# One group of weight transposes ahead of the first normalised tile, a first FFN piece that starts on half of its input, and weight transposes inside it two by two

## The chip, the cores and the metric

The kernel runs on one core of one Trainium2 chip. The metric is the device time of one execution in microseconds (us); the number compared is the median of the runs. The core has a matrix engine (TensorE: PE in the profile, with PEld for its weight loads), a vector engine (VectorE, DVE), a scalar engine (ScalarE, ACT), GpSimd (POOL), and queues that issue transfers (SyncE's is SP).

## What is computed

```
x = x + tanh(g_xattn) * matmul(fake_quant(layernorm(x)), fake_quant(ctx))   # per batch: 512x1024 by 1024x1024
n = layernorm(x)
base = n @ W_base.T + b_base                                                # 1024 -> 1024
gate = softmax(n @ W_gate.T);  thr = sigmoid(n @ W_thr + b_thr) * 0.125     # 8 experts
w = relu-like selection of (gate - thr), normalised over the experts
moe = sum over experts of w * (n @ A_e.T) @ B_e.T * 2                       # rank 16 each, 8*16 = 128
x = x + tanh(g_ffn) * (base + moe)
```

There are two batches of 512 rows, so eight row tiles of 128 rows, t = 0 to 7. `fake_quant` rounds to 8-bit integers; `layernorm` has no scale or shift.

## The kernel before

Every engine has its program written out by hand, and semaphores tie them together; each engine takes its own instructions in the written order, so a wait holds back all that stands behind it on that engine.

**Attention part.** For a batch, the normalised rows are quantised to small integers in bf16 (`q1`), transposed (`q1T`), and multiplied by the quantised context (`q2`) on TensorE: two halves h of 512 columns, four row tiles m each, eight matmuls of 128x512 per (h, m). VectorE adds each product to `xs` (`add_product(b, h, m)`, line 716, which counts up `x1_part`); corrections by columns are added by VectorE or POOL (lines 725 and 431). For batch 0 the second half runs through `second_half(0, ...)` (line 953), and the first seven groups of weight transposes (`early`) are put in after its row tiles 1 and 2. Behind its row tile 3 comes the stretch that the change touches (lines 1115 to 1119).

**FFN part.** The right-hand side is one array of 1162 columns: the 128 columns of A, nine gate columns and a pad, and the 1024 columns of W_base. Both operands are fp32, split into two parts, a high one (`WTh`, `lnTh`) and a low one (`WTl`, `lnTl`), and a product is the three matmuls high by high, high by low, low by high (lines 1045 to 1047). For row tile t, `combined(t, i)` computes piece i of three (388, 388 and 386 columns; other widths for the last tile) into a bank of PSUM of its own, over k = 0 to 7 slices of the contraction: 24 matmuls. After piece 0 the gates are computed on VectorE and ScalarE from its first columns; `moe` adds the expert part (lines 1069 to 1071).

**Transposes and splits.** Weights come in untransposed. `flip_weight(key)` transposes one group on TensorE: four 128x128 fp32 blocks, half of a 128-row tile of W, into one bank of PSUM. ScalarE then casts the bank to the high part (`split_hi`, line 509) and VectorE subtracts to get the low part (`split_lo`, line 730), which counts up `flip_read` and frees the bank. `flip_ln(t)` does the same with the normalised row tile: it waits for `ln_ready` (ScalarE's `normalise`, line 518) and transposes two groups, ("ln", t, 0) for contraction slices 0 to 3 and ("ln", t, 1) for slices 4 to 7. The list `flips` gives the order in which TensorE makes the groups; the lists on ScalarE (line 575) and VectorE (lines 822 to 832) follow it. A group waits in `flip_bank` until the group that had its bank before has been read.

The groups of `late` are W's tiles 2 to 7 in halves, late[0] to late[11], and then the two groups of B. W's tiles 0 to 3 lie in `ring`, 4 to 7 in `landing`. On TensorE before the change: row tile 3 of the second half, `flip_ln(0)`, late[0], a wait for `x1_part`, late[1], late[2], a wait until ("ln", 0, 1) has been split (line 1134), and `combined(0, 0)`, in which one group of late[3] to late[9] follows each of k = 1 to 7 (lines 1048 to 1051); ahead of the first of them stands a wait for all eight `add_product` of batch 0 (line 1049). Then late[10], late[11], `flip_ln(1)`, pieces 1 and 2. The groups of B follow k = 1 and k = 2 of piece 2. SP loads the context chunks of batch 1 into the slots of `ring` as the transposes of the weights in them are done (line 285), and stores row tiles.

Of the kernel before, what the change touches and what calls it, by code (L numbers as in the profile page):

```python
# [34 lines left out]
def gated_block(nc, x, ctx_in, g_x, g_f, x1_scale, x1_zp, x2_scale, x2_zp,  # L35
# [10 lines left out]
    KH = KT // NH  # L46
# [34 lines left out]
    early = [("A", 0, 0), ("A", 0, 1), ("gates", 0, 0)] + [("W", o, i) for o in range(2) for i in range(NH)]  # L81
    late = [("W", o, i) for o in range(2, O // P) for i in range(NH)] + [("B", 0, 0), ("B", 0, 1)]
    flips = [("q1", t) for t in range(MT)] + [("rows", 0), ("cols", 0, 0), ("cols", 0, 1)] + early
    flips += [("ln", 0, 0), ("ln", 0, 1)] + late[:3]
    for t in range(T):
        if t == A1_AFTER:
            flips += [("cols", 1, 0), ("cols", 1, 1)]
# [11 lines left out]
    for n, key in enumerate(flips):  # L99
        if key in early:  # L100
            i = (5, 0, 7, 6, 5, 0, 6)[early.index(key)]
        elif key == ("rows", 0):
            i = 2
        elif key in late:
            i = (5, 1, 2, 7, 3, 4, 5, 3, 4, 5, 3, 4, 5, 3)[late.index(key)]
        else:
            i = 6 + n_alternate % 2
            n_alternate += 1
        flip_bank_of[key] = i
        before_in_bank[key] = last_in_bank.get(i)  # L110
        last_in_bank[i] = key
# [5 lines left out]
    read_no = {key: n for n, key in enumerate(reads)}  # L117
# [10 lines left out]
    with es:  # L128
# [3 lines left out]
        def sem(name):  # L132
            return es.enter_context(nc.semaphore(name))
# [87 lines left out]
        flip_read = sem("flip_read")  # L221
# [146 lines left out]
        def prod_bank(h, m):  # L368
            return ((3, 4, 5, 0), (1, 2, 3, 4))[h][m]
# [96 lines left out]
        def _(act):  # L466
# [34 lines left out]
            def split_hi(key):  # L501

                act.wait_ge(flipped, flip_no[key] + 1)
                if key[0] == "ln" and key[1] >= 2:
                    act.wait_ge(base_part, NP * (key[1] - 1))
                if key[0] == "hw" and key[1]:
                    act.wait_ge(base_part, NP * key[1])
                src, hi, _ = split_views(key)
                nc.scalar.copy(hi, src).then_inc(flip_hi, 1)  # L509

            def normalise(t):
                if t - NW in by_dma:
                    act.wait_ge(ln_halved, by_dma.index(t - NW) + 1)
                elif t >= NW:
                    act.wait_ge(flipped, flip_no["ln", t - NW, 1] + 1)
                w = work[:, t % NW, :]
                act.wait_ge(coefs[1], t + 1)
                nc.scalar.activation(w, xs[:, t, :], ACT.Identity, bias=cf[:, 1, t, 4:5],  # L518
                                     scale=cf[:, 1, t, 3:4]).then_inc(ln_ready, 1)
# [52 lines left out]
            for key in early:  # L572
                split_hi(key)
            normalise(0)
            for key in [("ln", 0, 0), ("ln", 0, 1)] + late[:7]:
                split_hi(key)
            normalise(1)
            for key in late[7:10]:
# [56 lines left out]
        def _(dve):  # L635
# [74 lines left out]
            def add_product(b, h, m):  # L710
                n = (b * NH + h) * MT + m
                dve.wait_ge(prod_ready, n + 1)
                if h and not b and (b, h, m) not in own_col_adds:
                    dve.wait_ge(cols_added, col_adds.index((b, h, m)) + 1)
                part = xs[:, b * MT + m, h * H:(h + 1) * H]
                nc.vector.scalar_tensor_tensor(out=part, in0=bank[prod_bank(h, m)][:, :], scalar=CA, in1=part,  # L716
                                               op0=ALU.mult, op1=ALU.add).then_inc(x1_part, 1)
# [9 lines left out]
            def split_lo(key):  # L727
                dve.wait_ge(flip_hi, split_no[key] + 1)
                src, hi, lo = split_views(key)
                nc.vector.tensor_tensor(lo, src, hi.bitcast(F32), ALU.subtract).then_inc(flip_read, 1)  # L730
# [91 lines left out]
            for key in early[4:]:  # L822
                split_lo(key)
            add_product(0, 1, 2)
            split_lo(("ln", 0, 0))
            split_lo(("ln", 0, 1))
            add_product(0, 1, 3)
            for key in late[:3]:
                split_lo(key)
            ln_moments(1, 1)  # L830
            for key in late[3:10]:
# [58 lines left out]
        def _(pe):  # L890
# [100 lines left out]
            def flip_weight(key):  # L991
                if key[0] == "gates":
                    flip_gates()
                elif key[0] == "B":
                    flip_B(key[2])
                else:
                    flip_weights(*key)
# [21 lines left out]
            def flip_B(i):  # L1019
                pb = flip_bank(("B", 0, i))  # L1020
                pe.wait_ge(b_regrouped, 1)
                for j in range(4):
                    ins = nc.tensor.transpose(pb[:, j * P:(j + 1) * P], colbc[:, (4 * i + j) * P:(4 * i + j + 1) * P],
                                              idf[:, :])
                ins.then_inc(flipped, 1)

            def flip_ln(t):
                pe.wait_ge(ln_ready, t + 1)
                s = work[:, t % NW, :]
                for i in range(NH):  # L1030
                    pb = flip_bank(("ln", t, i))
                    for k in range(KH):
                        ins = nc.tensor.transpose(pb[:, k * P:(k + 1) * P],  # L1033
                                                  s[:, (i * KH + k) * P:(i * KH + k + 1) * P], idf[:, :])
                    ins.then_inc(flipped, 1)

            def combined(t, i, weights=(), inside=None):

                j = t % 2
                a, b = pieces_of(t)[i]  # L1040
                o = bank[3 * j + i][:, 0:b - a]
                weights = list(weights)
                for k in range(KT):
                    hi, lo = lnTh[:, j, k * P:(k + 1) * P], lnTl[:, j, k * P:(k + 1) * P]
                    mm(o, hi, WTh[:, k, a:b], start=(k == 0), stop=False, skip_group_check=True)  # L1045
                    mm(o, hi, WTl[:, k, a:b], start=False, stop=False, skip_group_check=True)  # L1046
                    ins = mm(o, lo, WTh[:, k, a:b], start=False, stop=(k == KT - 1), skip_group_check=True)  # L1047
                    if weights and k == 1:
                        pe.wait_ge(x1_part, NH * MT)
                    if weights and k:  # L1050
                        flip_weight(weights.pop(0))
                    if inside and k in inside:
                        inside[k]()
                if i == 0:
                    ins.then_inc(g_ready, 1)
# [22 lines left out]
            def flip_early(a, b):  # L1078
                pe.wait_ge(x1_part, MT)
                for key in early[a:b]:  # L1080
                    flip_weight(key)
# [26 lines left out]
            for k2 in range(CPH):  # L1108
                column_step(0, k2)
                if k2 >= 2:  # L1110
                    product_chunk(k2, range(MT))
            pe.wait_ge(row_terms, 1)
            second_half(0, {1: lambda: flip_early(0, 4),
                            2: lambda: flip_early(4, 7)})
            flip_ln(0)
            flip_weight(late[0])
            pe.wait_ge(x1_part, NH * MT - 2)
            flip_weight(late[1])
            flip_weight(late[2])
# [1 line left out]
            for t in range(T):  # L1121
                if t == A1_AFTER:
                    first_half({0: lambda: column_sums(0)})
                    pe.wait_ge(out_part, NP * t)
                    second_half(1, {1: lambda: column_sums(1)})
                    pe.wait_ge(x1_part, 2 * NH * MT - 1)
                if t >= 2:
                    pe.wait_ge(out_part, NP * (t - 1))
                if t == 1:
                    pe.wait_ge(flip_read, read_no[late[-1]] + 1)  # L1130
                if t in by_dma:
                    pe.wait_ge(ln_lo, by_dma.index(t) + 1)
                else:
                    pe.wait_ge(flip_read, read_no["ln", t, 1] + 1)
                combined(t, 0, late[3:10] if t == 0 else ())
                if t == 0:
                    for key in late[10:12]:
                        flip_weight(key)
                if t + 1 < T and t + 1 not in by_dma:
                    flip_ln(t + 1)  # L1140
                if t == 0:
                    pe.wait_ge(flip_read, read_no[late[5]] + 1)
                if t == A1_AFTER:
                    pe.wait_ge(x1_part, 2 * NH * MT)
                combined(t, 1)
                if t == 0:
                    flip_hw(t)
                    pe.wait_ge(flip_read, read_no[late[11]] + 1)
                    combined(t, 2, late[12:])
                else:  # L1150
                    combined(t, 2, inside={1: lambda: flip_hw(t), KT // 2: lambda: moe(t, (0, 1))})
                moe(t, (0, 1, 2) if t == 0 else (2,))
# [25 lines left out]
```

## Time and profile before

| | |
|---|---|
| median of three runs | 183.38 us (182.61, 183.38, 183.68) |
| the profiled execution | 184.68 us |
| its span, first to last instruction | 182.9 us |
| TensorE busy | 173.2 us, 95% of the span |
| VectorE, ScalarE, POOL busy | 63%, 50%, 40% |
| mean granted TensorE clock | 0.990 of full speed |

All times in the rows below are microseconds from the start of the span of that one execution. The profiled execution took 1.78 us more than its span, and 1.30 us more than the median of the runs. "PEld" rows give when TensorE takes up a weight load: they run ahead of the matmul that uses it.

### The profile page before, as it was taken

The page shows a single profiled execution, that of the slowest core. Times are in us where ns is not written, and L with a number is a line of the kernel's source. Part 1 is how long each engine was busy: PE and PEld are TensorE (multiplying, and loading weights), DVE is VectorE, ACT ScalarE, POOL GpSimd, SP SyncE. Part 2 cuts the span into 40 slices and gives each one's busy share as a digit, 9 for nine tenths or more (in the row PEclk, how much of TensorE's full clock was granted, in tenths as well). Part 3 has the DMA queues.
Part 4 walks back from the last instruction along what each step waited for, and adds up shares of the span by engine and source line. Part 5 has one row for each costly group of instructions (what it writes and reads, how often), then busy time and mean ns, then how long its engine had stood idle before and what let it go on. Part 6 is the DMA issues. An engine that isn't in the chain of part 4 may idle for free.

```text
span 182.9 us, 2896 instructions
## 1 busy us (share of the span) xinstructions
PE 173.2 (95%) x1058; PEld 150.6 (82%) x1058; DVE 115.2 (63%) x281; ACT 90.8 (50%) x123; POOL 72.3 (40%) x89
## 2 busy tenths in 40 slices
PE   4669999999999999999999999999999999999993
PEld 4565644768899999999964479999999999999993
DVE  0787886989878988887798654492551351351303
ACT  2179760485796965378710106133790880820300
POOL 3263002870101186286699999036410500500220
PEclk9996999999999999999999999999999999999999
DMA  6999999799430052045232000004407207102003
GB/s 213 332 390 388 383 409 411 243 378 387 154 117 3 30 200 115 4 86 118 87 61 115 0 0 0 4 0 92 138 0 142 91 0 162 69 4 115 2 0 115
DMA packets 19934, 25.39 MB, mean 139 GB/s; under 512 B 11207, under 2 KB 12615, under 8 KB 19920
## 3 DMA queue, kind: packets, MB, share of 16 engines
q1 hardware_dynamic: 19906, 25.21, 41.1%
q8 instruction: 8, 0.13, 0.3%
q14 instruction: 6, 0.05, 0.1%
q10 hardware_dynamic: 14, 0.00, 0.0%
HBM read 18.39 MB, written 4.19 MB: 123 GB/s over the span
## 4 chain that ended last, share of the span: by engine, by line
PE 88%; DVE 4%; DMA 3%; ACT 3%; issue 1%; ACTq 1%; POOL 0%
PE bank L1045 19%; PE bank L1047 19%; PE bank L1046 19%; PE bank L923 15%; PE bank L1005 3%; DMA rt<-in_L_xattn_x_zp_dram 3%; PE bank L1033 2%; PE bank L1069 2%; PE bank L1071 2%; PE bank L1070 2%; PE bank L981 2%; DVE st L662 1%; ACT WTh L509 1%; PE bank L909 1%; DVE q L684 1%; ACT q1u L476 1%
## 5 line engine op out<-in xcount | busy, mean ns | idle before, releaser
L1045 PE MATMUL bank<-WTh,lnTh 128*128 128x388 f32 (+3 forms) x192 | 67.3, 350 | 0.3 <-DVE lnTl L730 0.3
L1047 PE MATMUL bank<-WTh,lnTl 128*128 128x388 f32 (+3 forms) x192 | 65.1, 339 | 0.0
L1046 PE MATMUL bank<-WTl,lnTh 128*128 128x388 f32 (+3 forms) x192 | 65.0, 339 | 0.0
L1045 PEld LDWEIGHTS bank<-WTh,lnTh 128*128 128x128 f32 x192 | 36.1, 188 | 1.2 <-DVE lnTl L730 0.6
L1046 PEld LDWEIGHTS bank<-WTl,lnTh 128*128 128x128 f32 x192 | 36.2, 189 | 0.3
L1047 PEld LDWEIGHTS bank<-WTh,lnTl 128*128 128x128 f32 x192 | 36.2, 188 | 0.3
L437 POOL TENSOR_TENSOR xs<-xs,tb 128x1024 f32<-128x1024 f32 x8 | 19.3, 2418 | 39.4 <-ACT xs L491 39.4
L923 PE MATMUL bank<-q,q1T 128*128 128x512 bf16 x128 | 31.4, 391 | 0.2 <-DVE q L697 0.2
L923 PEld LDWEIGHTS bank<-q,q1T 128*128 128x128 bf16 x128 | 12.5, 100 | 14.6 <-issue 0.7
L431 POOL TENSOR_TENSOR xs<-xs,colbc 128x512 f32<-128x512 f32 x14 | 18.1, 1318 | 15.6 <-DVE xs L716 12.2
L662 DVE BATCH_NORM_STATS2 st<-xs 128x6 f32<-128x512 f32 x32 | 20.8, 684 | 5.1 <-DMA xs<-in_x_dram 4.2
L771 DVE SCALAR_TENSOR_TENSOR xs<-bank,con,xs 128x250 f32<-128x250 f32 (+5 forms) x24 | 12.7, 567 | 8.9 <-PE bank L1071 5.2
L420 POOL TENSOR_TENSOR colacc<-colacc,q 128x512 f16<-128x512 f16 x12 | 15.0, 1246 | 4.1 <-DVE q L697 2.9
L549 ACT ACTIVATE gt<-bank,con 128x1 f32<-128x1 f32 x8 | 2.1, 261 | 26.1 <-DVE gt L740 26.1
L404 POOL TENSOR_TENSOR cf<-cf,mhalf 128x1 f32<-128x1 f32 x8 | 4.4, 549 | 26.4 <-DVE cf L675 26.3
L518 ACT ACTIVATE work<-xs,cf 128x1024 f32<-128x1024 f32 x8 | 10.0, 1247 | 8.5 <-POOL cf L405 8.5
L697 DVE TENSOR_SCALAR q<-q2u 128x1024 bf16<-128x1024 uint8 x16 | 13.7, 873 | 0.5 <-ACT q2u L484 0.4
L716 DVE SCALAR_TENSOR_TENSOR xs<-bank,con,xs 128x512 f32<-128x512 f32 x16 | 11.3, 744 | 3.5 <-PE bank L923 3.4
L476 ACT ACTIVATE q1u<-xs,cf 128x1024 uint8<-128x1024 f32 x8 | 9.8, 1240 | 6.6 <-DVE q L687 3.8
L730 DVE TENSOR_TENSOR hwTl<-bank,hwTh 128x128 fp32r<-128x128 f32 x8 | 2.3, 291 | 16.7 <-ACT hwTh L509 16.7
L509 ACT CAST WTh<-bank 128x512 fp32r<-128x512 f32 (+1 forms) x19 | 10.1, 574 | 5.4 <-PE bank L1005 5.4
L730 DVE TENSOR_TENSOR WTl<-bank,WTh 128x512 fp32r<-128x512 f32 (+1 forms) x19 | 11.6, 657 | 0.8 <-ACT WTh L509 0.8
(102 smaller groups left out, 233.1 us busy)
## 6 DMA issues: line engine op xcount, KB each, us to landing
xs<-in_x_dram SPq DMA_DIRECT2D x8, 512.0 KB, 7.2
landing<-in_ctx_dram SPq DMA_DIRECT2D x8, 512.0 KB, 10.8
ring<-in_ctx_dram SPq DMA_DIRECT2D x8, 512.0 KB, 6.1
out_dram<-xs SPq DMA_DIRECT2D x7, 512.0 KB, 2.9
ring<-in_L_ffn_W_base_dram SPq DMA_DIRECT2D x4, 512.0 KB, 12.5
landing<-in_L_ffn_W_base_dram SPq DMA_DIRECT2D x4, 512.0 KB, 15.3
ring<-in_L_ffn_A_w_dram SPq DMA_DIRECT2D x1, 512.0 KB, 12.4
ring<-in_L_ffn_B_w_dram SPq DMA_DIRECT2D x1, 512.0 KB, 4.1
```

What stands on the lines that cost most here:

```text
L420: nc.gpsimd.tensor_tensor(colacc[:, h, :], colacc[:, h, :], tile, ALU.add).then_inc(col_added, 1)
L431: nc.gpsimd.tensor_tensor(part, part, colbc[:, h * H:(h + 1) * H], ALU.add).then_inc(cols_added, 1)
L437: nc.gpsimd.tensor_tensor(xs[:, t, :], xs[:, t, :], tb[:, :], ALU.add).then_inc(xb_ready, 1)
L509: nc.scalar.copy(hi, src).then_inc(flip_hi, 1)
L662: nc.vector.bn_stats(st[:, t, h, :], xs[:, t, h * H:(h + 1) * H]).then_inc(dve_step, 1)
L697: nc.vector.tensor_scalar(q, q2u[:, c % NU, :].rearrange("p (k n) -> p k n", k=2), -CENTRE, None, ALU.add).then_inc(q2_ready, 1)
L730: nc.vector.tensor_tensor(lo, src, hi.bitcast(F32), ALU.subtract).then_inc(flip_read, 1)
L771: nc.vector.scalar_tensor_tensor(out=part, in0=bank[3 * j + i][:, a:a + n], scalar=TGF, in1=part, op0=ALU.mult, op1=ALU.add).then_inc(out_ ...
L923: return mm(bank[prod_bank(h, m)][:, :], q1T[:, k, m * P:(m + 1) * P], q2[:, k, h * H:(h + 1) * H], start=(k == 0), stop=(k == KT - 1))
L1045: mm(o, hi, WTh[:, k, a:b], start=(k == 0), stop=False, skip_group_check=True)
L1046: mm(o, hi, WTl[:, k, a:b], start=False, stop=False, skip_group_check=True)
L1047: ins = mm(o, lo, WTh[:, k, a:b], start=False, stop=(k == KT - 1), skip_group_check=True)
```

## The change

On TensorE, late[0] goes ahead of `flip_ln(0)`. `combined(0, 0)` starts once ("ln", 0, 0) alone has been split, and ("ln", 0, 1) is waited for ahead of slice k = 4. The seven groups inside it follow k = 1, 3, 5 and 7, by two, two, two and one; the same code puts both groups of B behind k = 1 of piece 2. late[3] gets bank 6 in place of bank 7. The lists of ScalarE and VectorE follow: late[0] is split ahead of the two ln groups.

```diff
-    flips += [("ln", 0, 0), ("ln", 0, 1)] + late[:3]
+    flips += [late[0], ("ln", 0, 0), ("ln", 0, 1)] + late[1:3]
...
-            i = (5, 1, 2, 7, 3, 4, 5, 3, 4, 5, 3, 4, 5, 3)[late.index(key)]
+            i = (5, 1, 2, 6, 3, 4, 5, 3, 4, 5, 3, 4, 5, 3)[late.index(key)]
...
             normalise(0)
-            for key in [("ln", 0, 0), ("ln", 0, 1)] + late[:7]:
+            for key in [late[0], ("ln", 0, 0), ("ln", 0, 1)] + late[1:7]:
                 split_hi(key)
...
             add_product(0, 1, 2)
+            split_lo(late[0])
             split_lo(("ln", 0, 0))
             split_lo(("ln", 0, 1))
             add_product(0, 1, 3)
-            for key in late[:3]:
+            for key in late[1:3]:
                 split_lo(key)
...
                 for k in range(KT):
+                    if t == 0 and i == 0 and k == KH:
+                        pe.wait_ge(flip_read, read_no["ln", t, 1] + 1)
...
-                    if weights and k:
+                    if weights and k % 2:
                         flip_weight(weights.pop(0))
+                        if weights:
+                            flip_weight(weights.pop(0))
...
+            flip_weight(late[0])
             flip_ln(0)
-            flip_weight(late[0])
             pe.wait_ge(x1_part, NH * MT - 2)
...
-                    pe.wait_ge(flip_read, read_no["ln", t, 1] + 1)
+                    pe.wait_ge(flip_read, read_no["ln", t, 1 if t else 0] + 1)
```

## Rows read from the trace of the kernel before

**Rows 1.** The page: busy time by engine, and the chain that ended last by engine.

```profile
PE 173.2 (95%) x1058; PEld 150.6 (82%) x1058; DVE 115.2 (63%) x281; ACT 90.8 (50%) x123; POOL 72.3 (40%) x89
...
PE 88%; DVE 4%; DMA 3%; ACT 3%; issue 1%; ACTq 1%; POOL 0%
```

**Rows 2.** Windows: from:to, length, PE, PEld, DVE, ACT, POOL busy, clock, DMA share, GB/s.

```profile
39.30:42.20 2.90, 2.43 (x21) 2.23 (x21) 2.09 (x4) 2.15 (x6) 0.80 (x1) 1.00 0.98 370
...
61.50:180.00 118.50, 118.50 (x673) 109.16 (x673) 66.71 (x172) 52.10 (x69) 54.72 (x52) 1.00 0.23 64
...
13.70:18.30 4.60, 4.18 (x28) 2.42 (x29) 3.68 (x7) 4.34 (x7) 1.62 (x3) 0.67 1.05 387
```

**Rows 3.** Waits of the whole span: who <- for whom, total us, times, longest.

```profile
PEld bank L1005 <- DVE WTl L730: 0.5, 2, 0.4
...
PEld bank L1069 <- DVE BTl L730: 0.3, 1, 0.3
```

**Rows 4.** Timeline, weight loads, 34 to 43 us: start, length, instruction, count, [idle before].

```profile
34.20 1.50 PEld L923 LDWEIGHTS bank<-q,q1T 128*128 128x128 bf16 x8
35.82 1.47 PEld L1005 LDWEIGHTS bank<-idf,ring 128*128 128x128 f32 x12
37.26 1.50 PEld L923 LDWEIGHTS bank<-q,q1T 128*128 128x128 bf16 x8
39.42 0.86 PEld L1033 LDWEIGHTS bank<-idf,work 128*128 128x128 f32 x8 [0.66 <-ACT work L518]
...
42.14 0.19 PEld L1045 LDWEIGHTS bank<-WTh,lnTh 128*128 128x128 f32 x1 [0.55 <-DVE lnTl L730]
```

**Rows 5.** Timeline, ScalarE and VectorE, 36 to 45 us.

```profile
36.67 1.56 ACT L509 CAST WTh<-bank 128x512 fp32r<-128x512 f32 x3 [1.58 <-PE bank L1005]
38.11 1.26 ACT L518 ACTIVATE work<-xs,cf 128x1024 f32<-128x1024 f32 x1
40.12 1.07 ACT L509 CAST lnTh<-bank 128x512 fp32r<-128x512 f32 x2 [0.75 <-PE bank L1033]
...
40.74 1.29 DVE L730 TENSOR_TENSOR lnTl<-bank,lnTh 128x512 fp32r<-128x512 f32 x2 [0.81 <-ACT lnTh L509]
41.94 0.74 DVE L716 SCALAR_TENSOR_TENSOR xs<-bank,con,xs 128x512 f32<-128x512 f32 x1
42.60 1.87 DVE L730 TENSOR_TENSOR WTl<-bank,WTh 128x512 fp32r<-128x512 f32 x3
```

**Rows 6.** Timeline, weight loads inside and behind piece 0 of tile 0.

```profile
43.14 0.54 PEld L1005 LDWEIGHTS bank<-idf,ring 128*128 128x128 f32 x4
43.64 0.19 PEld L1045 LDWEIGHTS bank<-WTh,lnTh 128*128 128x128 f32 x1
...
44.11 0.54 PEld L1005 LDWEIGHTS bank<-idf,landing 128*128 128x128 f32 x4
...
47.41 0.42 PEld L1005 LDWEIGHTS bank<-idf,landing 128*128 128x128 f32 x4 [0.36 <-DVE WTl L730]
47.80 0.19 PEld L1045 LDWEIGHTS bank<-WTh,lnTh 128*128 128x128 f32 x1
...
50.84 0.91 PEld L1033 LDWEIGHTS bank<-idf,work 128*128 128x128 f32 x8
```

**Rows 7.** Timeline, VectorE and ScalarE, 46 to 49 us.

```profile
46.07 2.47 DVE L730 TENSOR_TENSOR WTl<-bank,WTh 128x512 fp32r<-128x512 f32 x4
...
47.36 1.25 ACT L518 ACTIVATE work<-xs,cf 128x1024 f32<-128x1024 f32 x1
```

**Rows 8.** Issue of W's loads in the timeline, and times to landing for the tiles ring and landing.

```profile
12.44 2.03 SPq L292 DMA_DIRECT2D ring<-in_L_ffn_W_base_dram  x4
...
14.51 2.40 SPq L273 DMA_DIRECT2D landing<-in_L_ffn_W_base_dram  x4
...
DMA to landing us min/median/max: 4.1/6.7/13.6
...
DMA to landing us min/median/max: 8.1/11.2/16.2
```

## The prediction

> **What bounds the kernel now.** I read the page first: TensorE is busy 95% of the span and holds 88% of the chain that ended last [rows 1]. Busy averages hide where it stands still, so I cut the span into windows. From 61.5 to 180 us TensorE is busy all of 118.50 us, at clock 1.00 [rows 2]. Nothing there waits, so whatever TensorE wins before 61.5 us should come through to the end in full, and whatever it loses too. In the window 39.30 to 42.20 it is busy 2.43 of 2.90 us [rows 2]. The timeline of weight loads shows why: ahead of the transposes of the normalised tile it idles 0.66 us for ScalarE's `normalise`, and ahead of the first FFN matmul, at 42.14, 0.55 us for VectorE's low part of the second ln group [rows 4]. Inside and behind piece 0 come two shorter waits for a bank, 0.5 us together [rows 3], the longer one of 0.36 us at 47.41 [rows 6]. I follow weight loads, not matmuls, since a matmul's end is modelled and a load shows when the engine takes up the next thing.
>
> How much is there to win at all? Row tile 3 of the product starts loading at 37.26; the like product before it took 35.82 - 34.20 = 1.62 us to the next transpose [rows 4], so without a wait transposes would start at 38.88. Twelve transposes take 37.26 - 35.82 = 1.44 us [rows 4], of which the first, behind a matmul, takes about 0.2: that is 0.11 each, 0.44 a group. The five groups between the product and the first FFN matmul are 20 transposes, some 2.3 us, so the first FFN load could come at 41.2 in place of 42.14: 0.95 us. The two bank waits add 0.5. So the ceiling is 1.5 us, 0.8% of the time.
>
> **The change, part by part.** No instruction of any engine is added or taken out but one wait on TensorE; the change moves things.
>
> *late[0] ahead of the ln groups, on TensorE.* It starts at 38.88. `ln_ready` comes at 38.11 + 1.26 = 39.37 [rows 5], which is when late[0]'s four transposes are through (38.88 + 0.55 = 39.43): late[0] fills the hole and ln's transposes start at 39.43, against 39.42 before. Its bank was read by then (its last user, an `early` group, was cast at 36.67, so split and seen by 36.67 + 0.62 + 0.80 = 38.09 by the steps of the next paragraph), and its weights are in: the loads into `ring` were issued by 14.47 and none took over 13.6 us, so they landed by 28.1; those into `landing` by 16.91 + 16.2 = 33.1 [rows 8]. SP's queue waits on the counter of transposes; its order is kept, and its transfers, for batch 1, start some tenths earlier. I take that at nothing; cover is the ten and more us until they are used.
>
> *The same on ScalarE and VectorE.* Here the moved group is on the path. In the like case a group's cast starts 36.67 - 35.82 = 0.85 us behind its first load [rows 4, 5]: late[0] is cast at 39.73. Two casts run 1.07 - 0.59 = 0.48 us apart [rows 5] (0.59 being one cast), so ln's first group is cast at 40.21, against 40.12. VectorE starts a low part 40.74 - 40.12 = 0.62 us behind the cast, and low parts run 41.94 - 40.74 over two, 0.60 us apart [rows 5]. So late[0]'s low part starts at 40.35, in what was a 0.81 us hole, ln's first at 40.95 (before: 40.74) and ln's second at 41.55 (before: 41.34). The moved group costs the ln groups 0.21 us.
>
> *Starting on the first half.* Before, TensorE's load came at 42.14, 0.80 us behind the start of the second group's low part at 41.34 [rows 4, 5]. Now it comes 0.80 us behind the first group's, at 40.95 + 0.80 = 41.75. The other groups (late[1], late[2]) are through by 41.2. The first FFN matmul is 0.39 us earlier. The new wait ahead of k = 4 costs nothing: the second group is split at 41.55 + 0.80 = 42.35, and k = 4 starts behind 45 us.
>
> *What is late next: the last product.* The wait at k = 1 for all eight `add_product` now matters. VectorE does it behind ln's second low part: at 42.15 (before: 41.94), for 0.74 us, and with 0.11 us until TensorE sees it (0.80 - 0.69) that is 43.00 [rows 5]. TensorE arrives 43.14 - 42.14 = 1.00 us behind its start [rows 4, 6], at 42.75, and stands 0.25 us. Behind that wait is everything on TensorE. VectorE itself is ahead from here: the low part of late[1] starts at 42.81 (42.15 + 0.66), in place of 43.20, and as VectorE runs through without a hole until late[6], late[3]'s moves from 46.07 [rows 7] to 45.68, late[4]'s to 46.28, late[5]'s to 46.88.
>
> *Two by two.* One k with a group takes 44.11 - 43.14 = 0.97 us [rows 6], of which the group is 0.44, so a bare k is 0.53; a group behind a drained engine takes 47.80 - 47.41 = 0.39 [rows 6], in a stream 43.64 - 43.14 = 0.50. The switch between transposes and matmuls thus costs nothing that a pair could save: 0.97 is 0.44 more than 0.53, and four transposes by themselves are 0.44. I take the saving at zero; the bounds are nothing and 0.06 us (0.50 less 0.44) for each of three switches. Step by step: pair 1 at 43.00, its end at 43.83; k = 2 and 3 take 0.47 + 0.53; pair 2 at 44.83 to 45.77; k = 4 and 5; pair 3 would start at 46.77. It needs late[4] read (46.28 + 0.80 = 47.08) and, for its second group, late[5] (47.68): before, late[8] came one k later and did not wait. So TensorE stands 0.31 us and then 0.2 us, goes on with k = 6 at 48.07 and reaches late[9] at 49.07. Then come late[9], late[10], late[11] at 0.50 + 0.44 + 0.44, and the transposes of ln 1 start at 50.45, against 50.84 [rows 6]. late[10] needs late[7] read: `normalise` of tile 1 moves with VectorE from 47.36 to 46.98 at the latest, ends at 48.23 [rows 7], and cast, low part and wake-up of 0.62 + 0.80 make 49.65, against 49.57 wanted; late[11] may likewise stand 0.1 us. That takes 0.1 off.
>
> *B two by two, in piece 2.* B's first group stays where it was and the second comes one k earlier. What TensorE waits for at the end of tile 0 is VectorE's second low part of B, 0.3 us [rows 3], and that hangs on the first group; I take no change, with bounds of nothing and a gain of 0.3.
>
> *Sum.* 0.39 won at the start of piece 0, 0.25 given back at k = 1 and 0.5 in pair 3, while the waits of 0.5 in the old order and what the earlier VectorE frees pay it back: 0.39 less 0.1 at the start of ln 1's transposes, so 0.3 to 0.4 us. Against the profiled execution, 184.68, that is 184.35; it stands 1.3 us above the median of the runs, and from the median of 183.38 I forecast 183.05.
>
> *A rule that speaks against it.* Twenty transposes stand in one run ahead of piece 0, and pairs of eight now stand inside it. In the window that holds the present run (8 of ln and 12 of W), with 0.47 us idle, the clock stayed at 1.00 [rows 2], the 2.4 GHz level. The Trainium skill, "TensorE: Matmul & The Clock Gate", Part 4: PE-mode transpose, says that transposes don't count as TensorE being busy for its clock. By that rule the matmuls behind them could run at 1.2 GHz, and the time would be that of the third rival below; the row speaks against it.
>
> **The rivals.**
>
> *First: the gain is given back whole.* If the cast of late[0] holds up ln by a full 0.60 us and not 0.21, piece 0 starts at 42.14 as before, and TensorE then stands at k = 1 for the last product (VectorE at 42.54, ready at 43.39, against 43.14). VectorE's later groups are where they were, pair 3 waits for late[5] (47.87 + 0.11 and its 0.69), k = 6 starts at 49.1 or so and the old waits of 0.5 are swallowed: ln 1 starts at 50.8 to 50.95. Time 183.3 to 183.5. For it: TensorE has three places where it follows VectorE, and VectorE's work is the same. Against it: VectorE had 0.81 us of hole ahead of its ln groups that late[0] now uses.
>
> *Second: more is won.* If the pairs saved the switch (0.2), the B wait went (0.3) and the waits at k = 1 and k = 5 were shorter by my rounding, the gain nears 1.0 us: 182.4. Only the ceiling of 1.5 (181.9) limits it. Against: pair 3 needs a low part 0.6 us later than the single group did.
>
> *Third, slower: the clock.* Place: the 24 matmuls of piece 0 behind the run of transposes. Price from the one stretch with a low clock, 13.70 to 18.30 at 0.67 [rows 2]: two thirds of 4.6 us, 3.0 us, were at the 1.2 GHz level, half of which, 1.5 us, is lost. Time 183.05 + 1.5 = 184.5. It decides as soon as the clock falls at all for more than 0.7 us there, since half of that eats the gain. Against it: the window at 1.00, and the change makes idle time in it less.
>
> That the change doesn't do what it says I rate at nothing: the waits and lists in the diff agree with each other.
>
> **How the numbers follow.** Forecast (a gain of 0.2 to 0.6 us) 0.62; given back 0.22; more won 0.12; the clock 0.04. The three runs of before span 182.61 to 183.68, so a median can be off by 0.3 us whatever the change. The range takes the forecast, the give-back and the near part of the second rival: 182.3 to 183.6. A measurement of this kernel tells about 0.5%, 0.9 us, from no change. Faster by more than that: the second rival in good part, and the forecast with luck, 0.13. Slower by more: the clock and a little for the unseen, 0.05. Within: 0.82.
>
> **What would show it.** Right: ln 0's transposes still at about 39.4, with late[0] ahead of them and no 0.66 us idle; ln's first low part near 40.95; the first FFN load near 41.75; a new wait of 0.25 us at k = 1 for line 716; waits at pair 3 for line 730 of some 0.5 us; ln 1's transposes near 50.5; nothing changed behind. Wrong: a clock under 1.00 between 39 and 50 us; a first FFN load at 42.1 or later; a wait at pair 3 over 1 us; or a new wait behind 61 us, which would mean that the later part isn't TensorE's alone.

## The result and the profile after

The changed kernel takes 182.84 us, against 183.46 us for the kernel before (medians of 21 runs each): a ratio of 0.9962, 95% interval 0.9947 to 0.9977, that is 0.4 to 1.0 us less. I had said 183.05 us, within 182.3 to 183.6, and that it would most likely be within 0.5%.

The profiled execution took 182.81 us, with a span of 181.0 us, against 184.68 and 182.9. Most of this difference of 1.9 us is not the change: row tile 3 of the product, with which the changed stretch begins, starts at 35.93 us here and at 37.26 us before [rows 4], though nothing ahead of it was touched. So I compare from there. Call M the time from the first weight load of row tile 3 to the first weight load of the expert part of tile 0 (line 1069 before, 1074 after). It was 24.24 us (61.50 - 37.26, the 0.34 us of idle ahead of its end being the 0.3 of [rows 3]) and is 59.59 - 35.93 = 23.66 us: 0.58 us less. From row tile 3 to the end of the span it was 145.64 us and is 145.07: 0.57 less, as far as spans given to 0.1 us can tell. What is won by the expert part stays won.

The page: busy time by engine and the chain by engine, which answer to [rows 1].

```profile
PE 172.3 (95%) x1058; PEld 150.6 (83%) x1058; DVE 115.1 (64%) x281; ACT 90.7 (50%) x123; POOL 72.3 (40%) x89
...
PE 90%; DVE 4%; DMA 3%; issue 1%; SPq 0%; ACT 0%
```

The windows, with the columns of [rows 2]: the stretch with the transposes, and the rest of the kernel.

```profile
37.50:41.50 4.00, 3.66 (x28) 3.26 (x26) 3.58 (x7) 3.08 (x6) 1.27 (x2) 1.00 1.00 383
...
59.60:178.00 118.40, 118.40 (x674) 109.20 (x673) 66.85 (x172) 52.16 (x69) 54.65 (x52) 1.00 0.24 64
```

The clock stays at 1.00 through the transposes, so the third rival is out, and from 59.6 to 178 us TensorE is busy all the time, as it was before from 61.5 to 180 us.

The waits of TensorE's weight loads from 35 to 62 us, which answer to [rows 3] and to the brackets in [rows 4, 6].

```profile
PEld bank L1048 <- DVE lnTl L730: 0.6, 1, 0.6
PEld bank L1006 <- DVE WTl L730: 0.5, 2, 0.3
PEld bank L1074 <- DVE BTl L730: 0.2, 1, 0.2
PEld bank L1006 <- DVE xs L716: 0.2, 1, 0.2
```

The wait for `normalise` is gone; one for the last product has come (line 716); the others are about as long as they were, some in other places. The timeline of weight loads shows where they are.

```profile
35.93 1.50 PEld L924 LDWEIGHTS bank<-q,q1T 128*128 128x128 bf16 x8
37.55 0.57 PEld L1006 LDWEIGHTS bank<-idf,ring 128*128 128x128 f32 x4
38.09 0.91 PEld L1034 LDWEIGHTS bank<-idf,work 128*128 128x128 f32 x8
...
40.42 0.19 PEld L1048 LDWEIGHTS bank<-WTh,lnTh 128*128 128x128 f32 x1 [0.55 <-DVE lnTl L730]
...
41.62 0.42 PEld L1006 LDWEIGHTS bank<-idf,ring 128*128 128x128 f32 x4 [0.18 <-DVE xs L716]
...
45.69 0.42 PEld L1006 LDWEIGHTS bank<-idf,landing 128*128 128x128 f32 x4 [0.31 <-DVE WTl L730]
46.29 0.42 PEld L1006 LDWEIGHTS bank<-idf,landing 128*128 128x128 f32 x4 [0.18 <-DVE WTl L730]
...
47.67 1.41 PEld L1006 LDWEIGHTS bank<-idf,landing 128*128 128x128 f32 x12
49.05 0.91 PEld L1034 LDWEIGHTS bank<-idf,work 128*128 128x128 f32 x8
...
59.59 0.19 PEld L1074 LDWEIGHTS bank<-BTh,hwTh 128*128 128x128 f32 x1 [0.24 <-DVE BTl L730]
```

Add 1.33 us (37.26 - 35.93) and these are the steps of the prediction: late[0] at 38.88 (38.88 predicted), the first FFN load at 41.75 (41.75), the first pair at 42.95 (43.00), late[7] at 47.02 (47.08), late[8] at 47.62 (47.68), late[9] at 49.00 (49.07). Only the last two rows are off: the transposes of ln 1 come at 50.38, where I had 50.45 and 0.1 to come on top, and the expert part 0.58 us earlier than before where I had 0.3 to 0.4.

VectorE and ScalarE, from their timelines, answer to [rows 5, 7].

```profile
38.40 0.59 ACT L509 CAST WTh<-bank 128x512 fp32r<-128x512 f32 x1 [0.36 <-PE bank L1006]
...
39.02 0.69 DVE L730 TENSOR_TENSOR WTl<-bank,WTh 128x512 fp32r<-128x512 f32 x1 [0.42 <-ACT WTh L509]
39.63 1.28 DVE L730 TENSOR_TENSOR lnTl<-bank,lnTh 128x512 fp32r<-128x512 f32 x2
40.82 0.74 DVE L716 SCALAR_TENSOR_TENSOR xs<-bank,con,xs 128x512 f32<-128x512 f32 x1
...
44.36 2.47 DVE L730 TENSOR_TENSOR WTl<-bank,WTh 128x512 fp32r<-128x512 f32 x4
...
45.38 1.24 ACT L518 ACTIVATE work<-xs,cf 128x1024 f32<-128x1024 f32 x1
...
47.12 1.29 DVE L730 TENSOR_TENSOR WTl<-bank,WTh 128x512 fp32r<-128x512 f32 x2 [0.29 <-ACT WTh L509]
```

late[0]'s low part stands in what was a hole of 0.81 us [rows 5], of which 0.42 is left. Behind it VectorE runs without a hole until late[6]; late[3]'s low part is at 8.43 us behind row tile 3, where it was at 8.81 (46.07 - 37.26 [rows 7]). That 0.38 us is what late[0]'s move wins on VectorE: in e3 below, which takes the move back, the low part is at 8.81 again.

One thing more moves. Tile 1's `normalise` needs ScalarE free and, from POOL, its coefficients (line 405), which follow VectorE's moments. Before:

```profile
46.86 0.19 POOL L405 TENSOR_TENSOR cf<-cf 128x1 f32<-128x1 f32 x1
```

After:

```profile
45.15 0.19 POOL L405 TENSOR_TENSOR cf<-cf 128x1 f32<-128x1 f32 x1
```

Before, `normalise` started 0.50 us behind POOL's instruction, at 47.36 [rows 7]; now it starts 0.23 us behind it, at 45.38.

### The profile page after: what moved, and what is told of

Its sections match the earlier page's. It is cut to its first block, busy times and chain, and to the rows that moved or that the text cites. A ratio compares the mean times of both kernels' runs of the same rounds, so it can differ in the third digit from the quotient of the medians.

```text
span 181.0 us, 2896 instructions
## 1 busy us (share of the span) xinstructions
PE 172.3 (95%) x1058; PEld 150.6 (83%) x1058; DVE 115.1 (64%) x281; ACT 90.7 (50%) x123; POOL 72.3 (40%) x89
## 4 chain that ended last, share of the span: by engine, by line
PE 90%; DVE 4%; DMA 3%; issue 1%; SPq 0%; ACT 0%
PE bank L1048 19%; PE bank L1050 19%; PE bank L1049 19%; PE bank L924 15%; PE bank L1006 4%; DMA xs<-in_x_dram 3%; PE bank L1074 2%; PE bank L1076 2%; PE bank L1075 2%; PE bank L1034 2%; PE bank L982 2%; DVE st L662 1%; PE bank L910 1%; DVE q L684 1%; PE bank L1065 0%
```

## The experiments

What had to be told apart: does VectorE's order of low parts set the pace of this stretch, so that the three edits work only together (theory A, the sum of the prediction taken further), or does each edit win its own gap of TensorE (theory B)? M tells them apart better than the times: 0.1 us is 0.05% of the time, and the intervals are some 0.2% to either side. Each M below comes from the one profiled execution of its kernel; how well it repeats, e12 shows.

### One edit undone at a time, and one alone

```diff
# e1_singles
-                    if weights and k % 2:
-                        flip_weight(weights.pop(0))
-                        if weights:
-                            flip_weight(weights.pop(0))
+                    if weights and k:
+                        flip_weight(weights.pop(0))
# e2_full_wait
-                    if t == 0 and i == 0 and k == KH:
-                        pe.wait_ge(flip_read, read_no["ln", t, 1] + 1)
...
-                    pe.wait_ge(flip_read, read_no["ln", t, 1 if t else 0] + 1)
+                    pe.wait_ge(flip_read, read_no["ln", t, 1] + 1)
# e3_late0_back
+            flip_ln(0)
             flip_weight(late[0])
-            flip_ln(0)
```

In e3 the lists of ScalarE and VectorE and `flips` go back with it. late[3]'s bank stays 6 in all three, so that part of the change was not undone by itself. By the trace it can't have mattered much: bank 7's last group, ln's second, is split by 40.91 us (39.63 + 1.28), and late[3] is taken up at 41.62. e4 is the kernel before with `if weights and k:` made the pairs of the change.

> The changed kernel with one thing undone: a single group of W behind each of k = 1 to 7 (and of B behind k = 1 and 2), as before. Measure M: from the first weight load of row tile 3's products to the first weight load of the expert part of tile 0; 24.24 us before, 23.66 after the change. Theory A (VectorE's order of low parts sets the pace, through the banks that TensorE waits for): late[7] still waits to the same moment, but late[6] is cast later, so tile 1's normalise and the casts of late[7] and late[8] come later, late[10] and late[11] wait some 0.2 to 0.45 us, and B's second low part ends 0.1 later: M 23.9 to 24.0. Theory B (each of the three edits wins what it takes from TensorE's own gaps, independently): the pairs win nothing, M 23.66, or 23.56 if the waits at the third pair go. Time: 0.1% over the changed kernel or the same.

> The changed kernel with one thing undone: piece 0 of tile 0 waits for both halves of the normalised tile. Theory A: the first FFN load is 0.60 us later, but the waits at k = 1 (0.2) and at the third pair (0.5) shrink or go, since VectorE is as early as it was: M 23.8 to 23.9. Theory B: the whole 0.4 to 0.6 us is lost: M 24.05 to 24.25.

> The changed kernel with one thing undone: late[0] goes back behind the normalised tile on TensorE, ScalarE and VectorE; the start on half the tile and the pairs stay. Theory A: piece 0 starts even a little earlier (41.67 on the clock of before) but VectorE's low parts of W are where they were before, so the third pair waits about 0.9 us and nearly all is given back: M 24.05 to 24.2. Theory B: the early start stays won: M 23.75 to 23.85.

> The kernel before with only the pairs (for W and for B). Theory A: the third pair waits for late[4] and late[5] some 0.4 and 0.2 us, which takes the place of the two waits of before: M 24.1 to 24.2 (0.1 from B). Theory B: pairs save the switch between transposes and matmuls, 0.06 each, and nothing is lost: M 24.0; or they cost the wait for late[5] and nothing is given back: M 24.5.

Measured:

| kernel | first FFN load, behind row tile 3 | ln 1's transposes | M | median us, ratio to before (95%) |
|---|---|---|---|---|
| before | 4.88 | 13.58 | 24.24 | 183.46 |
| changed | 4.49 | 13.12 | 23.66 | 182.84, 0.9962 (0.9947 to 0.9977) |
| e1, singles | 4.50 | 13.27 | 23.92 | 183.02, 0.9975 (0.9952 to 0.9997) |
| e2, full wait | 5.09 | 13.28 | 23.82 | 183.02, 0.9973 (0.9953 to 0.9993) |
| e3, late[0] back | 4.29 | 13.51 | 24.11 | 183.19, 0.9969 (0.9952 to 0.9986) |
| e4, pairs only | 4.88 | 13.52 | 24.14 | 183.29, 0.9993 (0.9971 to 1.0015) |

All four M lie inside the ranges of theory A and outside those of theory B. The times of the whole are in keeping, but can't tell the variants from each other, nor e4 from the kernel before.

e3 is the clearest. It starts the FFN part 0.20 us before the changed kernel does and its M is still 0.45 us longer. It loses the time at the third pair (weight loads, timeline):

```profile
46.04 0.42 PEld L1005 LDWEIGHTS bank<-idf,landing 128*128 128x128 f32 x4 [0.89 <-DVE WTl L730]
46.64 0.42 PEld L1005 LDWEIGHTS bank<-idf,landing 128*128 128x128 f32 x4 [0.18 <-DVE WTl L730]
```

TensorE stands 0.89 us for late[4]'s low part. An earlier start of TensorE by itself is worth nothing here: in e3 it has one, and M is 24.11 against e4's 24.14, which has none. In e2 the first load waits 0.60 us longer, and only 0.16 of it arrives in M, for the waits at k = 1 and at the third pair are gone:

```profile
41.11 0.19 PEld L1046 LDWEIGHTS bank<-WTh,lnTh 128*128 128x128 f32 x1 [1.15 <-DVE lnTl L730]
```

In e4 the third pair waits 0.40 and 0.18 us (timeline of weight loads), in place of the 0.36 and 0.18 of before [rows 6], by another order:

```profile
45.40 0.42 PEld L1005 LDWEIGHTS bank<-idf,landing 128*128 128x128 f32 x4 [0.40 <-DVE WTl L730]
46.00 0.42 PEld L1005 LDWEIGHTS bank<-idf,landing 128*128 128x128 f32 x4 [0.18 <-DVE WTl L730]
```

e1 shows what the pairs are for (ScalarE, VectorE and weight loads, timeline):

```profile
45.20 0.59 ACT L509 CAST WTh<-bank 128x512 fp32r<-128x512 f32 x1 [0.39 <-PE bank L1006]
45.69 1.25 ACT L518 ACTIVATE work<-xs,cf 128x1024 f32<-128x1024 f32 x1
...
47.44 1.29 DVE L730 TENSOR_TENSOR WTl<-bank,WTh 128x512 fp32r<-128x512 f32 x2 [0.63 <-ACT WTh L509]
...
48.78 0.42 PEld L1006 LDWEIGHTS bank<-idf,landing 128*128 128x128 f32 x4 [0.18 <-DVE WTl L730]
```

Singly, late[6] is transposed a k later and cast right ahead of `normalise`, which starts 45.69 - 35.90 = 9.79 us behind row tile 3 and not at 9.45. late[7]'s low part follows at 11.54 in place of 11.19, and late[11] stands 0.18 us for late[8]'s. By ln 1 that is 0.15 us; from there to the expert part it is another 0.11, with B's groups singly.

That the edits work together shows in `normalise` of tile 1 too. It starts 10.10 us behind row tile 3 before, 9.84 with the pairs alone (e4), 9.79 with late[0]'s move but singles (e1), and 9.45 with both. In e4 and in e3 (9.82) it is held by POOL's coefficients, of which it stands 0.22 to 0.23 us behind; in e1 it stands 0.57 us behind them and is held by late[6]'s cast. Either edit alone leaves the other hold in place.

### The wait at k = 1, and B

```diff
# e5_product_first (VectorE)
             split_lo(("ln", 0, 0))
-            split_lo(("ln", 0, 1))
             add_product(0, 1, 3)
+            split_lo(("ln", 0, 1))
# e7_B_singles (TensorE)
-                    if weights and k % 2:
+                    if weights and (k % 2 if i == 0 else k):
                         flip_weight(weights.pop(0))
-                        if weights:
+                        if weights and i == 0:
```

> The changed kernel with VectorE's last product of batch 0 ahead of the second half of the normalised tile, so that the wait at k = 1 (0.18 us) goes; nothing else. M is the time from the first weight load of row tile 3's products to the first of the expert part, 23.66 us after the change. Theory A (VectorE's later low parts set the pace): the third pair waits that much longer, late[7] still starts 9.76 us behind row tile 3, M 23.6 to 23.7. Theory B (each wait of TensorE counts by itself): M 23.45 to 23.55.

> The changed kernel with only B's two groups singly again, behind k = 1 and 2 of piece 2. Theory A: the wait ahead of the expert part is 0.34 again in place of 0.24, for B's second cast waits for its transposes; M 23.74 to 23.78. Rival: the 0.1 has to do with the earlier start of the whole and not with the pair: M 23.66.

e5: the wait at k = 1 is gone and M is 23.68 us. The third pair waits 0.38 and 0.18 us where it waited 0.31 and 0.18, and starts at 9.76 us behind row tile 3 as it did. Taking one wait away lengthened the next, as theory A says. (Of the 0.18 us only 0.07 appears there: behind a wait the first group goes through faster, 0.39 against 0.50 us [rows 6].) Time 183.10 us, ratio 0.9997 (0.9974 to 1.0019). Its interval only just meets that of the changed kernel's first measurement (0.9947 to 0.9977) and overlaps widely with that of its second (0.9953 to 1.0000, e12 below), so the times give no sign of a gain, and can't exclude a small loss.

e7: M is 23.76, with a wait of 0.31 us ahead of the expert part (0.24 with the pair); 182.93 us, 0.9970 (0.9946 to 0.9995). So putting B's groups together looks worth up to 0.1 us, at the edge of what M resolves: e12, with the pair, has a wait of 0.28 us. The stretch from ln 1's transposes to the expert part (M less the column before it in the table) says more, since several kernels can be set side by side. It is 10.54 to 10.62 us in the seven with the pair (the changed kernel, e2 to e5, e8, e12) and 10.63 to 10.66 in the three without it (before, e1, e7). The means are 0.07 us apart.

### Taking the ties to VectorE away

If banks tie TensorE to VectorE, other banks should free it. Bank 7 was last used by ln's second group and bank 6 by late[3].

```diff
# e8_banks
-            i = (5, 1, 2, 6, 3, 4, 5, 3, 4, 5, 3, 4, 5, 3)[late.index(key)]
+            i = (5, 1, 2, 6, 3, 4, 5, 7, 6, 3, 4, 5, 3, 4)[late.index(key)]
# e9_hi_first: e8 and e5, and in combined(0, 0)
                     mm(o, hi, WTl[:, k, a:b], start=False, stop=False, skip_group_check=True)
+                    if ahead and k == 0:
+                        continue
+                    if ahead:
+                        pe.wait_ge(flip_read, read_no["ln", t, 0] + 1)
+                        mm(o, lnTl[:, j, 0:P], WTh[:, 0, a:b], start=False, stop=False, skip_group_check=True)
                     ins = mm(o, lo, WTh[:, k, a:b], start=False, stop=(k == KT - 1), skip_group_check=True)
# ahead is t == 0 and i == 0 and k < 2; the wait in front of combined(0, 0) is for flip_hi of ("ln", 0, 0)
```

> The changed kernel with other banks alone: late[7] and late[8] go to banks 7 and 6 (read since long), late[9] to late[11] to 3, 4, 5 and B to 3 and 4, so that no group inside piece 0 waits for a low part of the last few. If the rest of the gain is held back by VectorE through the banks, both waits at the third pair go (0.31 and 0.18), no other takes their place, the transposes of ln 1 start 12.75 to 12.85 us behind row tile 3 (13.12 after the change) and M is 23.3 to 23.4: 0.2% under the changed kernel. Rival: VectorE's and ScalarE's work itself is the limit, and the time comes back as a wait at ln 1 or ahead of the expert part: M 23.6 or more.

> The banks of e8, the last product ahead of the second ln half, and the four matmuls of k = 0 and 1 that need only the high part ahead of the wait for the first low part. TensorE can start once ln's first half is cast: 3.95 to 4.05 us behind row tile 3 in place of 4.49. Then the first pair at 5.1 (5.69 before), and if VectorE keeps up until the transposes of ln 1, those start at 12.4 to 12.6, held by late[8]'s low part (bank 6): M 23.0 to 23.1, 0.3 to 0.35% under the changed kernel. If VectorE is the limit already in e8, M stays at e8's 23.3.

e8: 182.69 us, 0.9959 (0.9936 to 0.9981). Its waits, 35 to 62 us:

```profile
PEld bank L1048 <- DVE lnTl L730: 0.6, 1, 0.6
PEld bank L1074 <- DVE BTl L730: 0.3, 1, 0.3
PEld bank L1006 <- DVE xs L716: 0.2, 1, 0.2
```

The two waits for low parts of W are gone, ln 1 starts at 12.78 (13.12), and M is 23.37. Seven other bank numbers in a list of fourteen are worth 0.29 us in M, half as much as the whole change; the times of the two kernels can't be told apart.

e9: 182.40 us, 0.9946 (0.9924 to 0.9967). TensorE starts at 3.91, the first pair is at 5.09, M is 23.08. VectorE's list, behind ScalarE's cast, is the limit again, at the place foreseen (weight loads, and VectorE):

```profile
48.60 0.86 PEld L1034 LDWEIGHTS bank<-idf,work 128*128 128x128 f32 x8 [0.40 <-issue]
...
47.19 1.89 DVE L730 TENSOR_TENSOR WTl<-bank,WTh 128x512 fp32r<-128x512 f32 x3 [0.29 <-ACT WTh L509]
```

The profile names no releaser, but ln 1's first group uses bank 6, and late[8]'s low part there, the second of the three, starts at 47.80 and ends at 48.48.

### A version that beats both

```diff
# e10_moments_later: e9, and on VectorE and ScalarE
-            for key in late[1:3]:
+            for key in late[1:5]:
                 split_lo(key)
             ln_moments(1, 1)
-            for key in late[3:10]:
+            for key in late[5:10]:
...
-            for key in [late[0], ("ln", 0, 0), ("ln", 0, 1)] + late[1:7]:
+            for key in [late[0], ("ln", 0, 0), ("ln", 0, 1)] + late[1:9]:
                 split_hi(key)
             normalise(1)
-            for key in late[7:10]:
+            for key in late[9:10]:
# e11_B_first: e10, and
-                    if weights and k % 2:
+                    if weights and (k % 2 or i == 2):
```

> e9 with VectorE's moments of row tile 1 behind late[4]'s low part (not late[2]'s) and ScalarE's normalise of tile 1 behind the cast of late[8]. In e9 the transposes of ln 1 stood 0.40 us for late[8]'s low part, which stood behind its cast, and that behind normalise. If the order of the lists is the limit: late[8] is split 0.4 us earlier, the wait goes, ln 1 starts 12.2 us behind row tile 3 (12.60 in e9) and M (from there to the expert part) is 22.7 (23.08 in e9). If VectorE's work as such is the limit, the wait stays or moves to another group: M 23.0 or more.

> e10 with both groups of B behind k = 0 of piece 2 in place of k = 1, 0.53 us earlier. The last wait of TensorE ahead of the expert part (0.25 us for B's second low part) goes, since ScalarE is free 0.25 to 0.3 us before it now starts on B: M 22.45. Rival: ScalarE's scaling of the bias stands ahead of B's cast and holds it: M 22.6 to 22.7. Against the changed kernel that is 1.2 us, 0.65%, at the best.

> The changed kernel itself, for comparison within one set of runs and for the repeatability of M: 23.66 within 0.03, whatever the moment at which row tile 3 starts (35.9 in its first profile, 37.3 in that of before).

e10: 181.83 us, 0.9909 (0.9881 to 0.9937); e11: 181.94 us, 0.9918 (0.9893 to 0.9944), of 6 runs each. e12, the changed kernel again beside them: 182.95 us, 0.9976 (0.9953 to 1.0000), so by the medians they are 1.0 to 1.1 us under it, and 1.6 to 1.7 us under the kernel before (183.53 us in these runs). No interval of theirs meets e12's. M is 22.91 in e10, 22.59 in e11 and 23.71 in e12: it repeats within 0.05 us, a little less well than the 0.03 I had expected.

The waits that the orders were meant to remove are gone, but M is 0.1 to 0.2 us over both forecasts (22.7 and 22.45), and there is one new wait. In e10 ln 1's wait is gone (it starts at 12.21, 12.2 expected), but the transpose of `hw` waits 0.26 us. In e11 it is 0.24, and the wait ahead of the expert part is gone. So e11's M of 22.59 comes out next to the range of the rival (22.6 to 22.7), but not by the rival's wait for B. All waits of TensorE in e11 between 35 and 62 us, and VectorE's low parts of ln 1, with the weight load of `hw`:

```profile
PEld bank L1071 <- issue: 0.2, 1, 0.2
PEld bank L1006 <- DVE xs L716: 0.2, 1, 0.2
```

```profile
52.97 1.28 DVE L730 TENSOR_TENSOR lnTl<-bank,lnTh 128x512 fp32r<-128x512 f32 x2
...
53.77 0.14 PEld L1071 LDWEIGHTS bank<-idf,hw 128*128 128x128 f32 x1 [0.24 <-issue]
```

`hw` itself was ready at 51.79. Its transpose goes to bank 6, whose last group is ln 1's first, split from 52.97 to some 53.65. So I read this wait as one for the bank; another bank for `hw` wasn't tried. Between e10 and e11 M is 0.32 us apart, which the times (0.9909 and 0.9918) do not show: with six runs each they can't resolve 0.2%, so that e11 is faster than e10 rests on M alone.

## Why the prediction came out as it did

**Right, by its steps.** The fill of the 0.66 us hole by late[0], its price of 0.21 us on the ln groups, the start at 41.75, the new wait at k = 1 and both waits of the third pair came within 0.07 us of the forecast. That the wait at k = 1 and the third pair give part of the 0.39 back was right too, and e5 shows how: they follow VectorE's list, not each other. The time, 182.84 us, is 0.2 from the 183.05 forecast. The ceiling of 1.5 us was no ceiling for other changes: e11's M is 1.65 us under the kernel before. Its first term holds, since e9 starts the FFN part 0.97 us earlier where the ceiling had 0.95, but it left out the wait of 0.34 us ahead of the expert part, which e11 removes.

**Too small, in two places.** The sum said 0.3 to 0.4 us; M shows 0.58, so the mechanism was right and the gain was put at little more than half of its size. That the time came out 0.2 us from the forecast is no finer confirmation: the median of before was known to some 0.3 us. At the transposes of ln 1 the prediction's steps gave 0.39 less 0.1, that is 0.29 us; it is 0.46 (13.58 - 13.12). From there to the expert part they gave nothing; it is 0.12. Three statements of the prediction lie behind this. The first two are one error seen twice, and don't add up.

- *"I take the saving at zero"*, for the pairs. Their direct saving, at the switch, can't be told from zero: the cycle with a pair, 1.81 us from the first pair at 41.62 to the second at 43.43, is what its parts by the rows of before add up to (0.39 + 0.44 + 0.47 + 0.53 = 1.83). But with them late[6] is transposed and cast earlier, which lets tile 1's `normalise` start 0.34 us earlier than singly, and brings the low parts of late[7] and late[8] forward with it. e1 sizes this at 0.15 us by ln 1. I had looked at TensorE's own rate for the use of pairs, and not at what they do to ScalarE's queue.
- *"late[11] may likewise stand 0.1 us. That takes 0.1 off."* I had moved `normalise` with VectorE alone, from 47.36 to 46.98. It starts at 45.38 + 1.33 = 46.71, since what held it at 47.36 was late[6]'s cast, which the pairs bring forward; what holds it now is POOL's coefficients. So late[9] to late[11] run through in one, and nothing comes off.
- *"I take no change"*, for B. It is 0.05 to 0.1 us (e7), inside the bounds that I gave: 0 to 0.3. Why a pair is better here was not shown: B's two casts take 2.12 us with it and 2.15 without, its low parts 2.28 and 2.36.

**The rivals.** The first (given back whole) is out, though e3 and e4 show it to be nearly what happens without late[0]'s move: their M is only 0.13 and 0.10 us under that of before. The second (more won, 1.0 us) did not come either: the gain lies between its figure and the forecast's, at the upper end of the 0.2 to 0.6 us that the forecast was given. Of its parts the switch saves nothing, the waits at k = 5 were as computed, the wait at k = 1 was 0.07 us shorter, and B gave 0.05 to 0.1 of the 0.3. The third, by the rule of the Trainium skill, "TensorE: Matmul & The Clock Gate", Part 4: PE-mode transpose, by which transposes don't count as TensorE being busy in the same way, did not occur: 1.00 through the window of the transposes, and 1.00 from 41.5 to 52 us. That rule isn't refuted by it: the run here is twenty transposes, from 37.55 us on, and no run has a longer one. It had no price here.

## What to carry to other kernels

Where a busy engine is fed through banks that another engine must empty, its gaps are not its own: look at the emptying engine's list, find its holes, and move work into those. Here late[0] in VectorE's hole was worth 0.45 us with the other edits in place, while an earlier start of TensorE by itself moved the wait to the next bank. Before tuning orders, count which banks stand unused: on top of the change, seven other bank numbers won 0.29 us of M. And for a group of transposes, follow the whole round (transposes, cast, low part, next use of the bank) through all that stands in the same queues.

## What the runs showed that I had not expected

- The times of one kernel spread over more than the change is worth. In the first 21 runs they look like two groups: 182.50 to 182.63 (4 runs) and 183.24 to 183.88 (16) before (one run of 218.82 stands apart), 182.03 to 182.10 (5) and 182.54 to 183.34 (16) after. Each group moved by 0.5 to 0.6 us, which is M's difference; the larger difference of the medians, 0.62, and of the ratio, 0.70, is inside the interval with it. The mean clock is 0.998 or 1.000 in all five runs of the lower group after the change and in four of the upper one, and 0.988 to 0.991 in the other twelve. The gap is not firm: in the 35 runs of the kernel before beside e1 to e4, five lie between 182.63 and 183.2 (182.68 to 183.18), all at a clock of 1.00. What makes the spread, a start-up that costs up to a us or the early clock, stays open.
- A group of four fp32 transposes and a run of split-fp32 matmuls can be changed for each other at no cost that these rows show: 0.97 us for a k with a group [rows 6], 0.53 without and 0.44 for the group. The first group behind a wait is faster by 0.11 us (0.39 against 0.50), and the wait of 0.18 us that e5 took away was worth only 0.07 us at the next one.
